# Writing out the routed-expert loop of a two-layer attention and mixture-of-experts kernel, and scattering its results in token order

## The chip, the cores and the metric

The kernel runs on one core of one Trainium2 chip, in one launch. The time is the device time of that core in microseconds (us), lower is better. One core has TensorE (PE in the profile, with its weight loads as PEld), VectorE (DVE), ScalarE (ACT), GpSimd (POOL) and SyncE (SP). Each engine has a sequencer, which also executes register instructions, branches and waits and issues DMAs; where the profile speaks of it, it writes PEq or PEldq, DVEq, ACTq, POOLq, SPq.

## The reference

Input: `x` (16 x 256 tokens of 128 features) and a context of 16 x 1601 rows. Four blocks are added to `x` one after another, each on a layer norm of `x`: an attention with 16 heads over the context, a feed-forward with 16 experts of which each token takes 4, an attention with 2 heads, and at last the block that the change touches:

```
x = hidden.reshape(-1, 128)                       # 4096 tokens
shared = swiglu(x, shared_gate, shared_up, shared_down)
logits = x @ gate_w                               # 32 experts
ids, val = argmax(logits), max(logits)            # ONE expert for each token
xs = (x * sigmoid(val))[argsort(ids)]             # tokens sorted by expert
g, u = grouped_mm(xs, gate_w_e), grouped_mm(xs, up_w_e)
d = grouped_mm(silu(g) * u, down_w_e)             # 128 -> 256 -> 128
out = shared + d[inverse of the sort]
```

## The kernel before, in words

Each stage is a block in which every engine has its own instruction list; a block ends when all five engines have come to its end, and semaphores are then cleared, with one more meeting of all engines. Only the last stages matter here. Tokens lie in SBUF in 32 tiles of 128.

`l1_route` finds each token's expert and its row in an order sorted by expert, in which each expert begins on a new tile of 128 rows. It leaves `position` (the row of each token), `expert_of` (the expert of each tile) and `n_tiles`. There can be up to 63 tiles; with these inputs the trace shows 24 pairs of tiles, so 47 or 48 tiles. `l1_shared` computes the shared expert, while POOL scatters the scaled tokens with 32 indirect DMAs into the DRAM table `sorted_x` (L2256). Both tables, `sorted_x` and `sorted_y`, were filled with zeros in an early stage, `l0_experts`.

`l1_routed` goes through the pairs. Pair i has these steps: SP loads 256 rows (`load`, L2346); PE transposes them (`turn`, L2371) and DVE copies them to `rowsT` (L2431); PE multiplies them with the gate and up weights of the tiles' experts (`up`, L2388), ACT takes the silu (L2418), DVE multiplies (`hid`, L2437); PE transposes the result (`turn_hidden`, L2397), ACT copies it (L2422); PE multiplies with the down weights (`down`, L2406), DVE copies the result to `y` (L2444), and SP stores it to `sorted_y` (L2354). Which expert's weights are read is a register value: PE's sequencer loads two numbers from SBUF ahead of each `up`.

The order on each engine is given by `pipeline`: a hardware loop, each turn of which holds two steps k, and in which each stage runs `lead` pairs ahead, under an `If` on the number of tiles. On PE:

```
pipeline(pe, (0, turn_hidden), (1, up), (2, turn), (0, down))
```

So PE does turn_hidden(k), up(k+1), turn(k+2), down(k). The loop always runs its 14 turns, and 4 more steps are written out behind it; steps past the last pair are skipped branch by branch. The semaphores of this stage start at one (`start_at_one`: POOL raises 13 semaphores, then all engines meet), because the first turns of the loop have waits for buffers that are free.

`l1_gather` fetches each token's result with 32 indirect DMAs on POOL (L2468), one for each tile, in 8 groups of 4; behind each group DVE adds it to `x_sb` (L2476) and SP stores 256 KB to `out` (L2483).

Of the kernel before, what the change touches and what calls it, by code (L numbers as in the profile page):

```python
# [31 lines left out]
ONE = 1  # L32

# [1140 lines left out]
def l0_experts(nc, x_sb, xlnT, w1, b1, w2, weight, ident, ctx, gain, shift, wkv, gk, kT_dram, v_dram, raw_mask,  # L1174
               flag_scratch, flags, tables, cleared, qbd):
# [5 lines left out]
    with ExitStack() as st:  # L1181
        a = Alloc(nc, st)
        hid = a.sb("e_hid", [P, 2, 2, CH])
        zeros = a.sb("e_zeros", [P, 8, E])
# [28 lines left out]
        def _(sp):  # L1213
# [4 lines left out]
            sp.wait_ge(c_sem["consts"], ONE + 2)  # L1218
            with sp.Fori(0, CHUNKS) as c:
                for half in range(2):  # L1220
                    at = sp.snap((c * 2 + half) * KEYS + START[LASTW])

                    sp.wait_ge(c_sem["xn_ready"], ONE + c * 2 + half)
                    sp.dma_start(rows[:, half, :, :], ctx_rows[bass.ds(at, W), :].rearrange(
                        "(t p) e -> p t e", p=P)).then_inc(c_sem[f"loaded{half}"], 16)
                    row = sp.snap(c * (8 * P))
                    sp.dma_start(tables[half][bass.ds(row, 8 * P), :].rearrange("(p t) e -> p t e", p=P),
                                 zeros[:]).then_inc(cleared, 16)
            sp.wait_ge(cleared, 16 * CHUNKS * len(tables))
# [5 lines left out]
        def _(pool):  # L1235
            pool.memset(expo[:], -0.5).then_inc(c_sem["consts"], 1)
            pool.wait_ge(c_sem["consts"], ONE + 1)
            pool.memset(zeros[:], 0.0).then_inc(c_sem["consts"], 1)
            pool.wait_ge(c_sem["consts"], ONE + 2)
            pool.memset(qbd[:], 0.0).then_inc(c_sem["consts"], 1)  # L1240
            pool.wait_ge(c_sem["consts"], ONE + 3)
# [855 lines left out]
def l1_route(nc, xln, xlnT, gate, position, expert_of, n_tiles):  # L2097


    with ExitStack() as st:  # L2100
# [4 lines left out]
        num = a.sb("g_num", [P, E1], I32)  # L2105
# [12 lines left out]
        past = a.sb("g_past", [1, 2 * TP, E1])  # L2118
# [10 lines left out]
        def _(pool):  # L2129
# [4 lines left out]
            pool.wait_ge(consts, 4)  # L2134
# [5 lines left out]
        def _(pe):  # L2140
# [4 lines left out]
            pe.wait_ge(consts, 5)  # L2145
# [13 lines left out]
        def _(dve):  # L2159
# [5 lines left out]
            dve.wait_ge(consts, 5)  # L2165
# [16 lines left out]
            s.mark(dve.tensor_tensor(xln[:], xln[:], score[:].unsqueeze(2).broadcast_to([P, NT, E]), ALU.mult))  # L2182
# [30 lines left out]
            s.mark(dve.tensor_tensor(past[:], end[at][0:1, :].unsqueeze(1).broadcast_to([1, 2 * TP, E1]),  # L2213
# [4 lines left out]
            s.mark(dve.tensor_reduce(tile_expert[:], past[:], AX, ALU.add))  # L2218
# [3 lines left out]
            s.mark(dve.tensor_scalar(expert_of[:], tile_expert[:], float(E1 - 1), None, ALU.min))  # L2222
            s.mark(dve.tensor_tensor(before[cur][:], before[cur][:], ps_r[:], ALU.add))
            s.settle()
            s.mark(dve.tensor_tensor(before[cur][:], before[cur][:], size[:].unsqueeze(1).broadcast_to(full), ALU.add))
            s.settle()
# [8 lines left out]
def l1_shared(nc, x_sb, xlnT, wgu, wd, xln, position, sorted_x, cleared, n_cleared):  # L2235


    with ExitStack() as st:

        sent = Alloc(nc, st).sem("z_sent")  # L2240
# [11 lines left out]
        @block.gpsimd  # L2252
        def _(pool):
            pool.wait_ge(cleared, 16 * n_cleared)
            for t in range(NT):
                pool.indirect_dma_start(sorted_x, bass.IndirectOffsetOnAxis(ap=position[:, t:t + 1], axis=0),  # L2256
                                        xln[:, t, :], None).then_inc(sent, 16)
            pool.wait_ge(sent, 16 * NT)
# [40 lines left out]
def l1_routed(nc, ident, sorted_x, sorted_y, wgu, wd, expert_of, n_tiles):  # L2299

    with ExitStack() as st:
        a = Alloc(nc, st)
        rows = a.sb("x_rows", [P, 2, 2, E])
# [8 lines left out]
        ps_y = a.ps("x_ps_y", [P, 2, E])  # L2312
        sem = {n: a.sem("x_" + n) for n in (
            "loaded0 loaded1 rowsT_ps rowsT_sb gu_ps act_ready hid_ready hidT_ps hidT_sb y_ps y_sb stored0 stored1").split()}
        a.start_at_one()
        block = st.enter_context(nc.Block())

        def first(i):
            return isinstance(i, int) and i == 0

        def pipeline(eng, *stages):

            count = eng.value_load(n_tiles[0:1, 0:1], min_val=NT, max_val=TILES)
            for lead, step in sorted(stages, key=lambda stage: -stage[0]):
                for i in range(lead):
                    step(i, i % 2)
# [6 lines left out]
            for last in range(TP - 4, TP):  # L2333
                for lead, step in stages:
                    if last + lead < TP:
                        with eng.If(count > (last + lead) * 2):
                            step(last + lead, (last + lead) % 2)

        @block.sync
        def _(sp):  # L2340
            def load(i, half):
                row = i * 2 * P if isinstance(i, int) else sp.snap(i * 2 * P)

                if not first(i):
                    sp.wait_ge(sem["rowsT_ps"], ONE + i - 1)
                sp.dma_start(rows[:, half, :, :], sorted_x[bass.ds(row, 2 * P), :].rearrange(  # L2346
                    "(t p) e -> p t e", p=P)).then_inc(sem[f"loaded{half}"], 16)

            def store(i, half):
                row, y_at = i * 2 * P, ONE + i + 1  # L2350
                if not isinstance(i, int):
                    row, y_at = sp.snap(row), sp.snap(y_at)
                sp.wait_ge(sem["y_sb"], y_at)
                sp.dma_start(sorted_y[bass.ds(row, 2 * P), :].rearrange("(t p) e -> p t e", p=P),  # L2354
                             y[:, half, :, :]).then_inc(sem[f"stored{half}"], 16)
            pipeline(sp, (3, load), (0, store))

        @block.tensor
        def _(pe):
            experts = [[pe.alloc_register(f"x_expert{half}{t}") for t in range(2)] for half in range(2)]  # L2360

# [4 lines left out]
            def turn(i, half):  # L2366
                pe.wait_ge(sem[f"loaded{half}"], ONE + (i - half) * 8 + 16)
                if not first(i):
                    pe.wait_ge(sem["rowsT_sb"], ONE + i)
                for t in range(2):  # L2370
                    mm = pe.transpose(ps_t[:, t, :], rows[:, half, t, :], ident[:])  # L2371
                mm.then_inc(sem["rowsT_ps"], 1)

            def expert(half, t):
                return nc.s_assert_within(pe.snap(experts[half][t]), 0, E1 - 1, skip_runtime_bounds_check_because=(
                    "loaded with these bounds"))

            def up(i, half):
                for t in range(2):
                    pe.reg_mov(experts[half][t], pe.value_load(expert_of[0:1, bass.ds(i * 2 + t, 1)], min_val=0,  # L2380
                                                               max_val=E1 - 1))
                e = [expert(half, t) for t in range(2)]
                pe.wait_ge(sem["rowsT_sb"], ONE + i + 1)

                if not first(i):
                    pe.wait_ge(sem["hid_ready"], ONE + i - 1)
                for t in range(2):
                    mm = pe.matmul(ps_gu[half][:, t, :], rowsT[:, half, t, :],  # L2388
# [271 lines left out]
```

## Time and profile before

| | us |
|---|---|
| median of 3 runs (2164.11 to 2168.99) | 2166.72 |
| the profiled execution, its own time | 2166.84 |
| its span, first to last instruction | 2165.1 |
| shared expert and scatter, 1896.0 to 1951.6 | 55.6 |
| routed pairs, first `up` to last `y`, 1960.7 to 2107.9 | 147.2 |
| last `y` to the first gather, 2107.9 to 2117.7 | 9.8 |
| gather, add and store, to the end | 47.4 |

The stages are cut by the time at which an instruction of them begins or ends. A row of a view gives the engine, the source line, the operation, output<-inputs and the count; then the busy time and the idle time ahead of it with what ended it. "Issue" is idle time for which the profile shows no wait: there the sequencer was occupied with something that isn't counted as busy.

### The profile page before, as it was taken

How to read it: one execution, taken by the hardware profiler on the slowest of the kernel's cores; microseconds unless marked ns; L12 is line 12 of the kernel's file. 1: busy time of each engine (PE TensorE's matmuls, PEld its weight loads, DVE VectorE, ACT ScalarE, POOL GpSimd, SP SyncE). 2: the span in 40 equal slices, each digit the busy share in tenths (PEclk: the TensorE clock that was granted, in tenths of full speed). 3: DMA queues.
4: the chain of work that ended last, by engine and by line, in shares of the span. 5: the costliest groups of instructions: out<-in, count | busy, mean ns of one | idle time of the engine just before them, and what ended most of it. 6: DMA issues, size and time to landing. Idle time of an engine off the chain costs nothing. (4 is left out here: it accounts for less than half of the span.)

```text
span 2165.1 us, 37832 instructions
## 1 busy us (share of the span) xinstructions
PE 1653.8 (76%) x10928; PEld 1062.0 (49%) x10929; DVE 1066.5 (49%) x3463; ACT 865.3 (40%) x1269; POOL 307.2 (14%) x534
## 2 busy tenths in 40 slices
PE   1339999989999991589999999954499992386660
PEld 1114444444444440467777777744378882343430
DVE  5337666667667662334444444445356664621221
ACT  2225555555555551234444444423344441131110
POOL 1021111112111110010000000013200001050005
PEclk9569999999999996579999999976699996597995
DMA  2324334323433403001101110100011116011112
GB/s 75 72 53 63 50 55 61 54 44 61 59 50 55 63 11 93 1 35 49 44 34 48 44 44 34 48 11 0 6 52 41 43 39 233 0 39 34 44 39 78
DMA packets 89518, 105.87 MB, mean 49 GB/s; under 512 B 12116, under 2 KB 71670, under 8 KB 87286
## 3 DMA queue, kind: packets, MB, share of 16 engines
q1 hardware_dynamic: 76278, 87.99, 18.9%
q10 hardware_dynamic: 11008, 11.54, 1.6%
q0 software_dynamic: 2048, 4.20, 0.6%
q8 instruction: 78, 1.28, 0.3%
q14 instruction: 106, 0.87, 0.2%
HBM read 70.15 MB, written 33.55 MB: 48 GB/s over the span
## 5 line engine op out<-in xcount | busy, mean ns | idle before, releaser
L938 DVE CUSTOM_DVE_ANT_0 masked<-ps_s,mask_bf 128x512 bf16<-128x512 f32 x512 | 344.7, 689 | 147.7 <-PE ps_s L615 125.7
L1450 DVE SCALAR_TENSOR_TENSOR x_sb<-e_ps_y,weight,x_sb 128x128 f32 x512 | 144.2, 344 | 281.9 <-PE e_ps_y L1268 281.9
L1268 PEld LDWEIGHTS e_ps_y<-w,e_hid 128*128 128x128 f32 x2048 | 248.2, 192 | 57.4 <-issue 34.4
L615 PE MATMUL ps_s<-k_st,q_st 128*128 128x512 bf16 x512 | 196.9, 385 | 87.9 <-issue 44.9
L1268 PE MATMUL e_ps_y<-w,e_hid 128*128 128x128 f32 x2048 | 249.3, 275 | 0.0
L1368 ACT ACTIVATE e_hid<-e_ps_h,b 128x512 f32<-128x512 f32 x256 | 173.9, 687 | 165.1 <-PE e_ps_h L1255 159.7
L1255 PE MATMUL e_ps_h<-xlnT,w 128*128 x448 | 210.8, 593 | 0.0
L639 PE MATMUL ps_p<-q_st,k_st 128*128 128x256 bf16 x1048 | 201.1, 274 | 0.0
L827 ACT ACTIVATE probsT<-ps_p 128x1024 f32<-128x1024 f32 x130 | 133.2, 1024 | 96.8 <-PE ps_p L639 96.0
L827 ACT ACTIVATE xln<-ps_p 128x1024 f32<-128x1024 f32 x132 | 135.2, 1025 | 81.8 <-PE ps_p L639 81.0
L639 PEld LDWEIGHTS ps_p<-q_st,k_st 128*128 128x128 bf16 x1048 | 103.0, 98 | 85.2 <-issue 1.3
L615 PEld LDWEIGHTS ps_s<-k_st,q_st 128*128 128x128 bf16 x512 | 49.9, 97 | 171.2 <-DVE m_win L938 95.1
L635 PE MATMUL ps_p<-maskT,ident_bf 128*128 128x512 bf16 x320 | 121.6, 380 | 0.0
L212 PE MATMUL ln_pt<-ident,xln 128*128 128x128 f32 x96 | 22.7, 422 | 120.4 <-DVE xln L169 106.8
L1255 PEld LDWEIGHTS e_ps_h<-xlnT,w 128*128 128x128 f32 x448 | 76.5, 191 | 53.5 <-issue 53.5
L2021 DVE CUSTOM_DVE_ANT_0 b_scores<-b_ps_s,b_neg 128x768 f32<-128x768 f32 x64 | 61.1, 954 | 76.2 <-PE b_ps_s L1902 76.2
L821 ACT ACTIVATE q_st<-ps_p 3x1024 bf16<-3x1024 f32 x65 | 66.0, 1015 | 75.9 <-PE ps_p L626 75.7
L2388 PE MATMUL x_ps_gu<-wgu,x_rowsT 128*128 x96 | 56.4, 717 | 37.5 <-issue 36.5
L648 PE MATMUL ps_o<-xln,v 128*9 128x256 f32 x1056 | 82.7, 381 | 0.2 <-issue 0.2
L648 PE MATMUL ps_o<-probsT,v 128*9 128x256 f32 x1056 | 82.6, 385 | 0.0
L1901 PE MATMUL b_ps_s<-b_kT,qbd 128*128 128x512 f32 x128 | 66.9, 605 | 17.8 <-DMA b_kT<-kT_scratch 17.8
L212 PEld LDWEIGHTS ln_pt<-ident,xln 128*128 128x128 f32 x96 | 17.8, 219 | 124.5 <-DVE xln L169 111.4
(327 smaller groups left out, 2651.5 us busy)
## 6 DMA issues: line engine op xcount, KB each, us to landing
k_st<-k_parts SPq DMA_DIRECT2D x128, 128.0 KB
k_parts<-key_parts SPq DMA_DIRECT2D x16, 384.0 KB, 2.7
q_st<-q_parts SPq DMA_DIRECT2D x32, 192.0 KB
ctx_sb<-in_ctx SPq DMA_DIRECT2D x17, 256.0 KB, 19.4
e_rows<-in_ctx SPq DMA_DIRECT2D x16, 256.0 KB, 2.8
sorted_x<-e_zeros SPq DMA_DIRECT2D x8, 512.0 KB
sorted_y<-e_zeros SPq DMA_DIRECT2D x8, 512.0 KB
v_scratch<-e_v_out ACTq DMA_DIRECT2D x16, 256.0 KB, 2.0
```

What stands on the lines that cost most here:

```text
L615: pe.matmul(ps_s[j % 2][:], q_st[:, half, h, t * P:(t + 1) * P], k_st[:, half, h, :], start=True, stop=True).then_inc(sem["s_ps"], 1)
L635: pe.matmul(bank, ident_bf[:], mask[:, k, :].unsqueeze(1).broadcast_to([P, 2, S]), start=True, stop=False)
L639: mm = pe.matmul(bank[:, c, :], k_st[:, half, h, k * P:(k + 1) * P], q_st[:, half, h, :], start=False, stop=(c == 1))
L648: mm = pe.matmul(ps_o[32 * i:32 * i + DV, quad % 2, :], v[:, half, k, h, :], probsT[quad % 2][:, k, i, :], start=(k == 0), stop=(k == KT - 1),
L821: act.activation(q_st[SHIFTED, half, 4 * quad:4 * quad + 4, :], ps_p[step % 2][SHIFTED].rearrange("p a (h q) -> p (a h) q", q=S), ACT.Copy ...
L827: act.activation(probsT[quad % 2][:, k].rearrange("p (a h) q -> p a (h q)", a=2), ps_p[step % 2][:], ACT.Exp, scale=SCALE0).then_inc(sem[" ...
L938: dve.tensor_tensor_reduce(masked[:, j % 2, :], ps_s[j % 2][:], mask_bf[:, j // 4, wi, :], 1.0, NO_MAX, ALU.add, ALU.max, m_win[:, c:c + 1 ...
L1255: mm = pe.matmul(ps_h[e % 2][:, half, :], w1[:, e, half * P:(half + 1) * P], xlnT[:, bass.ds(c * CH, CH)], start=True, stop=True)
L1268: mm = pe.matmul(ps_y[e % 2][:, t, :], hid[:, e % 2, half, t * P:(t + 1) * P], w2[:, e, half, :], start=(half == 0), stop=(half == 1))
L1368: act.activation(hid[:, e % 2, half, :], ps_h[e % 2][:, half, :], ACT.Gelu, bias=b1[:, e, half:half + 1]).then_inc(h_sb, 1)
L1450: dve.scalar_tensor_tensor(x_t, ps_y[e % 2][:, t, :], w_t, x_t, ALU.mult, ALU.add).then_inc(y_added, 1)
L1901: pe.matmul(ps_s[n % 2][:, 0:W], q, kT[:, half, :], start=True, stop=True)
```

## The change

Routed stage: the hardware loop is gone. All 32 steps stand written out in the instruction lists; pairs 0 to 15 always exist and have no `If`, pairs from 16 on have one each, and steps 16 to 31 lie in blocks of four under one more `If`, so that steps 24 to 31 are passed with two branches. The semaphores start at zero. `up` runs two pairs ahead and `turn` three. `l1_route` packs the two experts of a pair into one number, and PE loads one number for the next pair between the two tiles of `up`. SP loads into six row buffers instead of two, in the SBUF of `xln`.

Results: each row of `sorted_x` is 136 numbers wide instead of 128, and carries its token's number behind the features. Unused rows carry 4096. `sorted_y` and its clearing are gone. POOL scatters each tile of `y` by these numbers to `token_y` in DRAM, in token order, with two indirect DMAs for each pair; rows with 4096 are out of bounds and left out. At the end ACT reads `token_y` in order with 8 plain DMAs of 256 KB; add and store stay as they were.

Around it: the layer norm writes to a new tile `sent` (128 x 32 x 136), `l1_route` has one more copy (8 numbers for each token and tile) and one more operation on 32 numbers, and the clearing writes rows of 136 to one table instead of rows of 128 to two.

```
-            with eng.Fori(0, TP // 2 - 2) as j:
-                for half in range(2):
-                    for lead, step in stages:
-                        i = j * 2 + half + lead
-                        with eng.If(count > i * 2):
-                            step(i, (half + lead) % 2)
+            def turn(k):
+                for lead, step in stages:
+                    i = k + lead
+                    if 0 <= i < SURE:
+                        step(i)
+                    elif SURE <= i < TP:
+                        with eng.If(count > i * 2):
+                            step(i)
+            for k in range(-max(lead for lead, step in stages), SURE):
+                turn(k)
+            for k in range(SURE, TP, 4):
+                with eng.If(count > k * 2):
+                    for more in range(4):
+                        turn(k + more)
...
+            def fetch_experts(i):
+                pair = pe.value_load(expert_pairs[0:1, i:i + 1], min_val=0, max_val=E1 * E1 - 1)
+                pe.reg_mov(experts[i % 4][0], pair % E1)
+                pe.reg_mov(experts[i % 4][1], pair // E1)
...
                 for t in range(2):
-                    mm = pe.matmul(ps_gu[half][:, t, :], rowsT[:, half, t, :],
+                    mm = pe.matmul(ps_gu[i % 2][:, t, :], rowsT[:, i % 2, t, :],
                                    wgu[:, bass.ds(e[t], 1), :].rearrange("p o c -> p (o c)"), start=True, stop=True)
+                    if t == 0 and i + 1 < TP:
+                        fetch_experts(i + 1)
...
-            pipeline(pe, (0, turn_hidden), (1, up), (2, turn), (0, down))
+            fetch_experts(0)
+            pipeline(pe, (0, turn_hidden), (2, up), (3, turn), (0, down))
...
-            pipeline(act, (0, down), (1, up))
+            pipeline(act, (0, down), (2, up))
...
-            pipeline(dve, (2, turn), (1, up), (0, down))
+            pipeline(dve, (3, turn), (2, up), (0, down))
...
+            def store(i):
+                pool.wait_ge(sem["y_sb"], i + 1)
+                for t in range(2):
+                    token = rows[:, i % DEPTH, t, E:E + 1].bitcast(U32)
+                    pool.indirect_dma_start(token_y, bass.IndirectOffsetOnAxis(ap=token, axis=0), y[:, i % 2, t, :],
+                                            None, bounds_check=NT * P - 1, oob_is_err=False).then_inc(stored[i % 2], 16)
+            pipeline(pool, (0, store))
...
-            for t in range(NT):
-                pool.indirect_dma_start(got[:, t, :], None, sorted_y, bass.IndirectOffsetOnAxis(
-                    ap=position[:, t:t + 1], axis=0)).then_inc(fetched[t // per], 16)
+            for g in range(GROUPS):
+                act.dma_start(got[:, part(g), :], token_y[g * per * P:(g + 1) * per * P, :].rearrange(
+                    "(t p) e -> p t e", p=P)).then_inc(fetched[g], 16)
```

## Rows read from the trace of the kernel before

**Rows 1.** The page: busy time of each engine, share of the span, instructions.

```profile
PE 1653.8 (76%) x10928; PEld 1062.0 (49%) x10929; DVE 1066.5 (49%) x3463; ACT 865.3 (40%) x1269; POOL 307.2 (14%) x534
```

**Rows 2.** Busy time by window: length, busy of PE, PEld, DVE, ACT, POOL, clock, DMA.

```profile
1896.00:1951.60 55.60, 46.63 (x192) 26.81 (x192) 15.87 (x24) 18.95 (x24) 30.91 (x32) 0.95 0.11 38
...
1960.70:2107.90 147.20, 101.68 (x428) 61.69 (x428) 33.72 (x70) 28.66 (x48) 0.00 (x0) 0.90 0.14 39
2107.90:2117.60 9.70, 0.00 (x0) 0.00 (x0) 0.00 (x0) 0.00 (x0) 0.00 (x0) 0.60 0.06 17
2117.60:2165.10 47.50, 0.00 (x0) 0.00 (x0) 5.64 (x8) 0.00 (x0) 31.77 (x32) 0.50 0.31 89
```

**Rows 3.** Waits from 1950 to 2166: who waited for whom, total, times, longest.

```profile
PE x_ps_gu L2388 <- issue: 36.5, 23, 1.8
...
PE x_ps_h L2397 <- DVE x_hid L2437: 7.6, 18, 1.5
```

**Rows 4.** Timeline of one step: start, duration, engine, line, operation.

```profile
1987.00 1.98 PE L2388 MATMUL x_ps_gu<-wgu,x_rowsT 128*128 x4 [1.42 <-issue]
...
1988.82 0.38 PE L2371 MATMUL x_ps_t<-ident,x_rows 128*128 128x128 f32 x2
...
1989.02 0.60 ACT L2418 ACTIVATE x_act_g<-x_ps_gu 128x512 f32<-128x512 f32 x1 [2.80 <-PE x_ps_gu L2388]
1989.03 1.06 PE L2406 MATMUL x_ps_y<-wd,x_hidT 128*128 x8
1989.23 0.42 DVE L2431 COPY x_rowsT<-x_ps_t 128x256 f32<-128x256 f32 x1 [4.03 <-PE x_ps_t L2371]
1989.64 0.69 DVE L2437 TENSOR_TENSOR x_hid<-x_act_g,x_ps_gu 128x512 f32<-128x512 f32 x1
...
1990.46 0.65 PE L2397 MATMUL x_ps_h<-ident,x_hid 128*128 128x128 f32 x4 [0.37 <-DVE x_hid L2437]
...
1992.90 2.98 PE L2388 MATMUL x_ps_gu<-wgu,x_rowsT 128*128 x4 [1.78 <-issue]
```

**Rows 5.** Sequencer instructions of line 2380, the load of expert numbers: min/median/max ns.

```profile
L2380 PEldq FUSED_REGOPS  x118: 42/118/167, 1959.4 to 2100.9; - x118
L2380 PEldq TENSOR_LOAD <-expert_of x48: 297/304/576, 1959.1 to 2100.0; - x48
```

**Rows 6.** Branches of PE behind the last pair, lines 2331 (2107 to 2117) and 2336.

```profile
L2331 PEldq COMPARE_BRANCH  x16: 202/202/208, 2107.1 to 2112.1; - x16
```

```profile
L2336 PEldq COMPARE_BRANCH  x13: 202/208/339, 2112.6 to 2115.9; - x13
```

**Rows 7.** Timeline of the tail: last y, first gather, first add, a longer gather.

```profile
2107.44 0.42 DVE L2444 COPY x_y<-x_ps_y 128x256 f32<-128x256 f32 x1 [2.44 <-PE x_ps_y L2406]
...
2117.67 0.98 POOL L2468 DMA_INDIRECT xln<-sorted_y,position  x1 [180.41 <-PEq L2457]
...
2123.91 0.69 DVE L2476 TENSOR_TENSOR x_sb<-x_sb,xln 128x512 f32<-128x512 f32 x1 [16.05 <-DMA xln<-sorted_y,position]
2123.97 1.45 POOL L2468 DMA_INDIRECT xln<-sorted_y,position  x1 [0.30 <-issue]
```

**Rows 8.** Lines 2256 (scatter) and 2468 (gather): ns each, and us to landing.

```profile
L2256 POOL DMA_INDIRECT sorted_x<-xln,position x32: 954/959/1207, 1896.9 to 1936.3; - x32
...
DMA to landing us min/median/max: 2.2/2.2/2.5
```

```profile
L2468 POOL DMA_INDIRECT xln<-sorted_y,position x32: 940/945/1453, 2117.7 to 2157.9; - x32
```

**Rows 9.** DMA from 2117 to 2166, SP's queue: packets, MB, share of 16 engines.

```profile
q1 hardware_dynamic: 4224, 2.10, 14.6%
```

**Rows 10.** A stage that is written out: window 1575 to 1777, and its instruction queue (1590 to 1780).

```profile
1575.00:1777.00 202.00, 199.72 (x1337) 164.08 (x1336) 123.85 (x330) 88.87 (x191) 0.00 (x0) 1.00 0.16 42
```

```profile
q8 instruction: 10, 0.16, 0.3%
```

**Rows 11.** SP's waits from 1950 to 2166: the meeting of start_at_one.

```profile
SPq L46 <- PEq L46: 1.2, 1, 1.2
```

More of the change, by code:

```diff
@@ L2094, with l1_route @@
 SLOTS = 2 * TP * P
[L2097 removed]
+def l1_route(nc, sent, spare, xlnT, gate, position, expert_pairs, n_tiles):
     with ExitStack() as st:
@@ L2312, in l1_routed @@
         ps_y = a.ps("x_ps_y", [P, 2, E])
+        loaded = [a.sem(f"x_loaded{n}") for n in range(DEPTH)]
+        stored = [a.sem(f"x_stored{half}") for half in range(2)]
         sem = {n: a.sem("x_" + n) for n in (
-            "loaded0 loaded1 rowsT_ps rowsT_sb gu_ps act_ready hid_ready hidT_ps hidT_sb y_ps y_sb stored0 stored1").split()}
-        a.start_at_one()
+            "rowsT_ps rowsT_sb gu_ps act_ready hid_ready hidT_ps hidT_sb y_ps y_sb").split()}
         block = st.enter_context(nc.Block())
-        def first(i):
-            return isinstance(i, int) and i == 0
@@ L2339, in _, with await_stored @@
+            for k in range(-max(lead for lead, step in stages), SURE):
[4 more added lines that the diff above has]
+                        turn(k + more)
+        def await_stored(eng, i):
+            eng.wait_ge(stored[i % 2], 32 * (i // 2 + 1))
         @block.sync
         def _(sp):
[L2341 to L2356, printed above, removed]
+            def load(i):
+                if i >= DEPTH:
+                    await_stored(sp, i - DEPTH)
+                sp.dma_start(rows[:, i % DEPTH, :, :], sorted_x[i * 2 * P:(i + 1) * 2 * P, :].rearrange(
+                    "(t p) e -> p t e", p=P)).then_inc(loaded[i % DEPTH], 16)
@@ L2358, in _ @@
+            pipeline(sp, (0, load))
         @block.tensor
         def _(pe):
-            experts = [[pe.alloc_register(f"x_expert{half}{t}") for t in range(2)] for half in range(2)]
+            experts = [[pe.alloc_register(f"x_expert{n}{t}") for t in range(2)] for n in range(4)]
             for registers in experts:
@@ L2364, in _, with expert @@
                     pe.reg_mov(register, 0)
[L2366 to L2369, printed above, removed]
+            def fetch_experts(i):
+                pair = pe.value_load(expert_pairs[0:1, i:i + 1], min_val=0, max_val=E1 * E1 - 1)
+                pe.reg_mov(experts[i % 4][0], pair % E1)
+                pe.reg_mov(experts[i % 4][1], pair // E1)
+            def expert(i, t):
+                return nc.s_assert_within(pe.snap(experts[i % 4][t]), 0, E1 - 1, skip_runtime_bounds_check_because=(
+                    "the loaded pair is bounded"))
@@ L2370, in turn @@
+            def turn(i):
+                pe.wait_ge(loaded[i % DEPTH], 16 * (i // DEPTH + 1))
+                pe.wait_ge(sem["rowsT_sb"], i)
                 for t in range(2):
-                    mm = pe.transpose(ps_t[:, t, :], rows[:, half, t, :], ident[:])
+                    mm = pe.transpose(ps_t[:, t, :], rows[:, i % DEPTH, t, 0:E], ident[:])
                 mm.then_inc(sem["rowsT_ps"], 1)
-            def expert(half, t):
-                return nc.s_assert_within(pe.snap(experts[half][t]), 0, E1 - 1, skip_runtime_bounds_check_because=(
-                    "loaded with these bounds"))
@@ L2378, in up @@
-            def up(i, half):
-                for t in range(2):
[L2380 to L2387, printed above, removed]
-                    mm = pe.matmul(ps_gu[half][:, t, :], rowsT[:, half, t, :],
+            def up(i):
+                e = [expert(i, t) for t in range(2)]
+                pe.wait_ge(sem["rowsT_sb"], i + 1)
+                if i >= 2:
+                    pe.wait_ge(sem["hid_ready"], i - 1)
+                for t in range(2):
+                    mm = pe.matmul(ps_gu[i % 2][:, t, :], rowsT[:, i % 2, t, :],
```

177 lines of the change are left out of this document (93 added, 84 removed).

## Prediction

> **What bounds the kernel now.** I read the page first: PE is busy for 76% of the span and no other engine for half of it [rows 1]. That is a mean over stages with different limits and says little here, since the change touches only what lies behind 1950 us. So the second view is busy time by window [rows 2]. In the stage of the routed pairs PE is busy 101.7 of 147.2 us at a clock of 0.90, DVE 33.7, ACT 28.7, POOL nothing. In the last 47.5 us PE does nothing and POOL is busy 31.8 us. Between them lie 9.7 us in which no engine is busy at all. The three together are 204 us, and each has a limit of its own.
>
> Third, the waits say what fills PE's idle time in the pairs: `up` (L2388) stood 36.5 us behind "issue", 23 times, at most 1.8 us each, and `turn_hidden` 7.6 us behind DVE's `hid` [rows 3]. The timeline of one step shows why the two are one chain [rows 4]. `up` starts at 1987.00; ACT takes the silu at 1989.02 and DVE multiplies from 1989.64 to 1990.33; `turn_hidden` follows at 1990.46, having waited 0.37; then PE is idle for 1.78 and the next `up` starts at 1992.90. A step is the chain matmul, silu, product, transpose, register work, matmul: 5.9 us here, 147.2 / 24 = 6.1 on average. The register work is the load of two expert numbers, 0.30 us each at the median, with arithmetic of 0.12 around them [rows 5]; it can't start before the wait ahead of it on PE's sequencer has ended.
>
> The last part is read from the tail [rows 7]: the last `y` is copied at 2107.44 to 2107.86, the first gather starts at 2117.67, and the first add at 2123.91. In between, PE passes 16 + 13 branches at 0.20 and more each, until 2116.1 [rows 6]; the gather's record names PE's queue as what it waited for. Then 32 gathers of 0.945 us with 0.30 between them [rows 8] pace everything: 32 x 1.25 = 40 us.
>
> **The change part by part.** *Around the stage.* `l1_route`, where DVE's operations follow each other, gets a copy of 256 elements for each partition and one operation on 32. The copy of 128x256 took 0.42 [rows 4], which bounds each from above; I take 0.5 together (0.2 to 0.8). The wider rows in layer norm and scatter keep their element counts but for 8 in 136. POOL's 32 scatters end at 1937, 14 us ahead of their stage's end [rows 2, 8], so 6% more bytes stay hidden; without that cover it would be 2 us. The clearing halves its bytes in a stage far ahead, on a queue that nobody waits for there: nothing, and at worst a third small fill on POOL. `start_at_one` goes: 1.2 us for SP [rows 11], on the path, since SP's first load comes behind it. The first experts are loaded before the first rows arrive instead of behind `turn`: about 1 us. Sum of this part: -1.7.
>
> *The pairs.* With `up` two pairs ahead, `hid` of pair k is made a whole step before `turn_hidden(k)` asks for it, so the 0.37 goes and the sequencer is no longer held there. What is left on PE is its own work. Starts in [rows 4] give 1.82 for `up` and 0.21 for `turn`; `down` is 1.06 and `turn_hidden` 0.65 long, and where other matmuls follow at once about 0.17 of each is overlap (`turn` lasts 0.38 and is followed after 0.21). So 1.82 + 0.21 + 0.89 + 0.48 = 3.4 us. Is anything else slower? DVE: 0.42 + 0.69 + 0.42 = 1.5. ACT: 2 x 0.60 = 1.2. POOL, new here: two scatters at 0.96 with 0.30 between, 2.5 [rows 8]; it has 0.9 us to spare. `down(k)` waits for ACT's copy of `turn_hidden(k)`, which is covered by `up(k+2)`, and `up` waits for DVE's copy behind `turn`, covered by `down` and `turn_hidden`. The buffer of `y(k)` must be stored by `y(k+2)`: 0.1 + 2.5 + 2.2 - 1 = 3.8 us against 6.8. SP waits for the same stores before it loads a row buffer again, six pairs on; a store is four steps old by then.
>
> PE's sequencer is the close one. The idle 1.42 to 1.78 and the 0.65 of transposes ahead of it hold two loads and their arithmetic, an `If` and two waits: about 0.75 for a load with its arithmetic. Now there is one load, and two divisions at 0.12 more: about 1 us. It stands between the two tiles of `up`, whose first half keeps PE occupied for 0.9. Beside it are some 12 register operations and waits at 0.1 and the dispatch of 36 instructions; with 1 us for the latter (an estimate, no row shows it alone) the sequencer needs about 3.2, just under PE's 3.4. From pair 16 on four branches are added, 0.1 to 0.2 each: about 3.8. So I take 3.4 for 14 steps and 3.8 for 7.
>
> The sum from first `up` to last `y`: the first two steps at the low clock with the copy behind each `turn` exposed, 4 each, 8; then 14 x 3.4 + 7 x 3.8 = 74; then the last `up` and `down` 2.7 and two pairs without cover, transposes, ACT, `down` at 2.4 each, and the copy 0.4: 8. Together 90 in place of 147.2: -57.
>
> *The tail*, 2107.9 to 2165.1 = 57.2 before. PE's 29 branches become two, so the stage ends when the last scatter has landed: 1.3 for the first, 2.2 from the start of the second, 0.1: 3.6 behind the last `y`. Meeting, clearing, next block: 1.0 (PE's last branch to the first gather took 1.5). Then ACT's DMAs. A packet of 512 bytes took 0.146 x 16 x 49 us / 4224 = 27 ns [rows 9], so 4096 of them on 16 engines take 6.9 us; reading and writing 13.9. With 1.5 until the first bytes, 0.9 for the last to land and 1.6 for the end as before, 18. The adds are 0.7 each and hide. 22.6 in place of 57.2: -34.6.
>
> Sum: 2165.1 - 1.7 - 57 - 34.6 = 2071.8 for the span. The profiled execution's own time is 1.7 above its span and within 0.1% of the median, so the time is 2073.5, say **2074 us**.
>
> *A rule on written-out code.* A stage whose PE code is written out shows 10 packets on the instruction queue of PE, 0.3% of 16 x 190 us, so 0.9 us each, while PE is busy 199.7 of 202 us at full clock [rows 10]: no fetch shows. The Trainium skill, Runtime: NRT & Kernel Launch, section Instruction fetch mechanics, says that instructions come in blocks of 256, the next one during the current, and that a taken branch out of the window forces a fetch before execution goes on. By the first half of it the sum stands as it is; by the second the two branches at the end may each wait for a block, which 3.6 us of scatter cover.
>
> *A rule on POOL.* The gather at 2123.97, just behind an add at 2123.91 whose inputs both lie in SBUF, took 1.45 in place of 0.945 [rows 7, 8]. The Trainium skill, SBUF — State Buffer, section Who interferes with whom, says that a copy of VectorE in a two-port mode locks GpSimd out. Whether the copies of `rowsT` and `y` out of PSUM do so no row shows; if each held up a scatter for its 0.42, POOL's step would be 3.4, as long as PE's, and the sum would grow by some 2 us.
>
> **The rivals.** *The sequencer is the bound.* If dispatch costs twice what I take, or the load stays exposed between the tiles, a step is 4.3 or more: 21 x 0.8 = +17, **2091**. For it: 36.5 us of issue [rows 3]. Against: the work per step is halved, and it lies beside matmuls. *POOL is the bound.* With 1.45 for each scatter, as beside DVE, a step of POOL is 3.5 and hides; if the bounds check and the missing rows make it 2.1, it is 4.8: 24 x 1.1 = +27, **2101**. It decides from 1.5 each. *Instruction blocks stall PE.* About 60 instructions a step make 6 blocks; at 0.9 to 2 us each +5 to +12, **2083**; against it [rows 10]. *Slower than before.* The wait for a free `y` buffer takes the place of the old chain. Two steps can't be shorter than 3 us and the landing of a scatter. The rest of the change is worth 36 us, so it gets slower from a step of 7.6, a landing of 12 us; at 13 us a step is 8.1: 24 x (8.1 - 7.6), **2179**. The same kind of DMA lands in 2.2 to 2.5 [rows 8]. *Half of it.* The stage is faster, but the reads in order bring little, because the stores of `out` bound the end as well: +12, **2086**. Against: they took 27 ns a packet and stood idle between groups.
>
> **How the numbers follow.** My forecast 0.60, the sequencer 0.18, POOL 0.07, blocks 0.07, the stores 0.05, slower 0.03. The forecast's own range is 2064 (3.4 in every step, fill 6, tail 2 shorter) to 2084 (clock 0.90 as before, 21 x 0.35 more; fill 2 longer). The range that holds 8 in 10 reaches on to the rivals of PE's side: 2063 to 2098. About 0.2% (4 us) is what a measurement can tell from no change; every case but one lies far beyond it: faster 0.96, same 0.01, slower 0.03.
>
> **What would show it.** Right: issue ahead of `up` nearly gone, `up` starting every 3.4 to 3.9 us at a clock near 1.0, the stage about 90 us, the first ACT read about 5 us behind the last `y`, the end 18 behind that. Wrong: POOL busy nearly without pause, or DVE's `y` copy waiting for a store; idle "issue" ahead of `up`'s second tile; an instruction packet at the start of each gap; a clock that stays at half.

## The result, and the profile after

The changed kernel takes 2073.39 us, the median of 4 runs (2071.95 to 2077.69); the kernel before took 2167.22 beside it (2164.11 to 2168.99). The ratio is 0.9572 with a 95% interval of 0.9553 to 0.9591. The forecast was 2074. The profiled execution's own time is 2071.95 and its span 2070.2, against 2166.84 and 2165.1.

The page's line of busy times, to be read against [rows 1]: PE and POOL have moved by 36 and 15 us, the span by 95.

```profile
PE   1618.0 (78%) x10831; PEld 1054.0 (51%) x10929; DVE 1067.4 (52%) x3465; ACT 864.9 (42%) x1269; POOL 322.1 (16%) x552
```

Busy time by window, as in [rows 2]: the shared stage, first `up` to last `y`, last `y` to the first read, that read to the end, and last the 21 steps in the middle of the pairs.

```profile
1894.00:1949.20 55.20, 46.48 (x192) 26.81 (x192) 15.85 (x24) 18.95 (x24) 30.86 (x32) 0.95 0.12 40
1955.50:2042.50 87.00, 83.84 (x430) 55.46 (x430) 34.10 (x71) 28.66 (x48) 44.42 (x46) 0.95 0.21 56
2042.50:2052.60 10.10, 0.00 (x0) 0.00 (x0) 0.00 (x0) 0.00 (x0) 2.75 (x3) 0.66 0.06 16
2052.60:2070.20 17.60, 0.00 (x0) 0.00 (x0) 5.54 (x8) 0.00 (x0) 0.00 (x0) 0.50 0.82 239
1964.90:2034.10 69.20, 69.20 (x379) 47.48 (x379) 30.33 (x64) 24.94 (x42) 39.24 (x40) 1.00 0.23 62
```

The pairs take 87.0 us in place of 147.2. In their middle PE is busy for 69.20 of 69.20 us at full clock, 3.30 a step: what is left is PE's own work. The tail is 27.7 in place of 57.2. The first `up` starts at 1955.5, not 1960.7. So -60.2, -29.5 and -5.2 make the -94.9 of the span.

Among PE's waits in this stretch there is no "issue" ahead of `up` and no wait of `turn_hidden` for `hid` any more (36.5 and 7.6 in [rows 3]); `up` waits only in the fill, three times, 1.4 us in all, for DVE's copy `rowsT`. The largest are engines that wait for work, which costs nothing.

```profile
POOL token_y L2463 <- DVE x_y L2454: 55.7, 22, 34.5
DVE x_rowsT L2441 <- PE x_ps_t L2384: 52.4, 24, 5.8
...
PE x_ps_t L2384 <- DMA xln<-sorted_x: 5.9, 1, 5.9
```

The timeline of one late step, with four `If`s in it, answers to [rows 4]. `up` starts at 2007.96 and the next at 2011.22; `turn_hidden` follows `down` with no wait, since its `hid` was made a step earlier.

```profile
2007.96 1.88 PE L2393 MATMUL x_ps_gu<-wgu,x_rowsT 128*128 x4
...
2009.04 0.98 POOL L2463 DMA_INDIRECT token_y<-x_y,xln  x1 [1.00 <-DVE x_y L2454]
...
2009.68 0.38 PE L2384 MATMUL x_ps_t<-ident,xln 128*128 128x128 f32 x2
...
2009.89 1.06 PE L2413 MATMUL x_ps_y<-wd,x_hidT 128*128 x8
...
2010.32 0.98 POOL L2463 DMA_INDIRECT token_y<-x_y,xln  x1 [0.30 <-issue]
2010.51 0.69 DVE L2447 TENSOR_TENSOR x_hid<-x_act_g,x_ps_gu 128x512 f32<-128x512 f32 x1
...
2010.79 0.60 PE L2404 MATMUL x_ps_h<-ident,x_hid 128*128 128x128 f32 x4
```

The timeline of the tail, against [rows 7]. The last `y` is copied behind 2.35 us of idle time of DVE, put down to its buffer; but its `down` ended only at 2041.67, so the buffer itself cost 0.4. The last scatter starts at 2044.88; from there 7.7 us pass until ACT's first read.

```profile
2040.44 1.23 PE L2413 MATMUL x_ps_y<-wd,x_hidT 128*128 x8 [0.77 <-ACT x_hidT L2432]
...
2042.05 0.42 DVE L2454 COPY x_y<-x_ps_y 128x256 f32<-128x256 f32 x1 [2.35 <-DMA token_y<-x_y,xln]
...
2044.88 0.98 POOL L2463 DMA_INDIRECT token_y<-x_y,xln  x1 [0.30 <-issue]
2052.60 4.63 ACTq L2486 DMA_DIRECT2D xln<-token_y  x7
2055.54 1.50 DVE L2493 TENSOR_TENSOR x_sb<-x_sb,xln 128x512 f32<-128x512 f32 x2 [13.07 <-DMA xln<-token_y]
```

What stands in those 7.7 us is shown only by the instructions of the block's own line (L2314), where each engine closes the block: a DRAIN of 3983 ns on POOL, which begins when the last scatter has landed. The other engines were through 3 us and more before.

```profile
L2314 DVEq DRAIN  x1: 55/55/55, 2042.5 to 2042.5; - x1
L2314 PEldq DRAIN  x1: 72/72/72, 2044.5 to 2044.5; - x1
...
L2314 POOLq DRAIN  x1: 3983/3983/3983, 2047.7 to 2047.7; - x1
```

Two rows by source line belong to rivals: the scatters of `y`, and PE's branches out of the outer `If`s.

```profile
L2463 POOL DMA_INDIRECT token_y<-x_y,xln x48: 980/982/994, 1969.5 to 2044.9; - x48
...
DMA to landing us min/median/max: 2.1/2.4/3.4
```

```profile
L2348 PEldq COMPARE_BRANCH  x4: 65/201/2992, 2016.1 to 2041.4; - x4
```

The last row holds two branches that were not taken (0.065 us each) and the two that skip steps 24 to 31 (0.34 and 2.99).

### The profile page after: what moved, and what is told of

Same layout as the page of the kernel before. It is cut to its first block and busy times, and to the rows that moved or that the text cites. A ratio compares the mean times of both kernels' runs of the same rounds, so it can differ in the third digit from the quotient of the medians.

```text
span 2070.2 us, 36886 instructions
## 1 busy us (share of the span) xinstructions
PE 1618.0 (78%) x10831; PEld 1054.0 (51%) x10929; DVE 1067.4 (52%) x3465; ACT 864.9 (42%) x1269; POOL 322.1 (16%) x552
## 5 line engine op out<-in xcount | busy, mean ns | idle before, releaser
L617 PE MATMUL ps_s<-k_st,q_st 128*128 128x512 bf16 x416 | 160.5, 386 | 87.5 <-issue 46.9
L637 PE MATMUL ps_p<-mask_kept,ident_bf 128*128 128x512 bf16 x204 | 78.8, 386 | 0.0
L214 PE MATMUL ln_pt<-ident,xln 128*128 128x128 f32 x64 | 14.4, 403 | 82.0 <-DVE xln L171 72.3
L552 POOL TENSOR_TENSOR a_passed<-a_zeros 128x1 f32<-128x1 f32 x64 | 12.4, 193 | 397.7 <-DVE neg_m L962 285.0
```

The costliest lines, as they stand in the source:

```text
L617: pe.matmul(ps_s[j % 2][:], q_st[:, half, h, t * P:(t + 1) * P], k_st[:, half, h, :], start=True, stop=True).then_inc(sem["s_ps"], 1)
L637: pe.matmul(bank, ident_bf[:], mask[:, k, :].unsqueeze(1).broadcast_to([P, 2, S]), start=True, stop=False)
```

## The experiments

Times are medians of 4 runs. "Stage" is first `up` to last `y` in the profiled execution, "tail" is from there to the end; the changed kernel has 87.0 and 27.7 (87.3 and 27.7 in its second profile, `after_again`). The stages ahead are the same code in the changed kernel and in nine of these, and yet the last add of the shared stage ended between 1946.4 and 1955.3 us in their profiles. So a few us of a total can be spread from there, and stage and tail say more than totals do.

| run | us | ratio to before (95%) | stage | tail |
|---|---|---|---|---|
| changed | 2073.39 | 0.9572 (0.9553 to 0.9591) | 87.0 | 27.7 |
| after_again | 2072.80 | 0.9556 (0.9524 to 0.9589) | 87.3 | 27.7 |
| loads_ahead | 2076.23 | 0.9571 (0.9543 to 0.9598) | 90.1 | 27.6 |
| lead_one | 2082.65 | 0.9601 (0.9572 to 0.9630) | 99.2 | 28.5 |
| lead_one_loads_ahead | 2121.12 | 0.9778 (0.9750 to 0.9806) | 135.6 | 29.4 |
| before_unrolled | 2147.93 | 0.9904 (0.9874 to 0.9934) | 132.2 | 54.4 |
| old_tail | 2097.80 | 0.9672 (0.9652 to 0.9693) | 86.3 | 52.9 |
| fused_end | 2066.89 | 0.9529 (0.9513 to 0.9544) | 87.7 | 22.9 |
| flat_ifs | 2071.40 | 0.9556 (0.9536 to 0.9577) | 85.7 | 27.0 |
| early_rows | 2066.71 | 0.9532 (0.9492 to 0.9573) | 85.9 | 21.8 |
| depth5 | 2091.78 | 0.9649 (0.9631 to 0.9667) | 105.2 | 28.2 |
| depth4 | 2195.23 | 1.0108 (1.0073 to 1.0142) | 207.2 | 27.3 |
| extra_scatters | 2117.90 | 0.9761 (0.9729 to 0.9792) | 124.1 | 36.1 |

**What broke the chain: the lead, the loads, or writing out?** Four kernels.

```
lead_one
-            pipeline(pe, (0, turn_hidden), (2, up), (3, turn), (0, down))
+            pipeline(pe, (0, turn_hidden), (1, up), (2, turn), (0, down))
(ACT and DVE likewise)
```

> The changed kernel with its leads put back to those of before on PE, ACT and DVE: up runs one pair ahead, turn two. Everything else stays: written out, one load for a pair between the tiles, new result path. If the second step of lead is what broke the chain, the chain up, silu, product, transpose, up comes back without its register work: 3.4 from the start of up to the end of hid, 0.1, 0.5 for the transposes, so a step of 4.0 to 4.1 in place of 3.27, some 22 x 0.8 = 18 us, 2091. If the gain came from writing out and from the halved register work alone, a step stays near 3.3 and the time near 2073.

```
loads_ahead
             def fetch_experts(i):
-                pair = pe.value_load(expert_pairs[0:1, i:i + 1], ...)
-                pe.reg_mov(experts[i % 4][0], pair % E1)
-                pe.reg_mov(experts[i % 4][1], pair // E1)
+                for t in range(2):
+                    pair = pe.value_load(expert_pairs[0:1, i:i + 1], ...)
+                    pe.reg_mov(experts[i % 4][t], pair // E1 if t else pair % E1)
             def up(i):
+                fetch_experts(i)
...
-                    if t == 0 and i + 1 < TP:
-                        fetch_experts(i + 1)
```

> The changed kernel, leads kept, with two loads for a pair (the pair number is loaded twice and divided once each) directly ahead of up, where the kernel before had them. That is one load more for PE's sequencer and none of it between the tiles. If the sequencer has 0.7 us to spare in each step and runs ahead of PE, as its wait for rowsT in the changed kernel says, the time grows by 0 to 0.3 us a step, so 2074 to 2081. If register work ahead of up is always exposed, whatever the lead, it is 2 x 0.55 us a step, 24 x 1.1 = 26 us: 2099.

The third kernel has both edits:

> Both edits: up one pair ahead and two loads ahead of up. If the register work costs only where the sequencer has just been held by the wait for hid, it now stands in the chain and costs its full 1.1 us a step on top of lead_one: step 5.1 to 5.2, 24 x 1.9 = 45 us, 2118. If the two edits simply add up, it is lead_one plus loads_ahead, 2092 to 2099.

```
before_unrolled (the kernel before)
-            with eng.Fori(0, TP // 2 - 2) as j:
-                for half in range(2):
-                    for lead, step in stages:
-                        i = j * 2 + half + lead
-                        with eng.If(count > i * 2):
-                            step(i, (half + lead) % 2)
-            for last in range(TP - 4, TP):
+            for last in range(TP):
```

> The kernel before with its hardware loop written out as 32 steps, each stage under its If as it was; leads, loads, row buffers and result path as before. If the chain with the register work bounds the step, only the loop's index arithmetic goes: step from 5.9 to about 5.3, 24 x 0.6 = 14 us less, 2153. If writing out is the larger part of the gain, a step falls to 4.3 or less and the time to 2128 or less. If writing out costs by instruction blocks, the time is above 2160.

Each edit alone costs little, +12.2 and +3.1 us of stage; together they cost 48.6. So they don't add up: two loads ahead of `up` hide while the sequencer runs ahead of PE, and a lead of one costs only a short chain while no load stands in it. With both, the chain of [rows 4] is back, register work included. The waits of lead_one_loads_ahead show both of its links:

```profile
PE x_ps_gu L2394 <- issue: 29.2, 23, 1.4
...
PE x_ps_h L2403 <- DVE x_hid L2445: 7.0, 20, 1.1
```

and one of its steps shows them in place: `turn_hidden` waits 0.30, the next `up` stands 1.30 behind it, 5.35 us after the last one.

```profile
1989.64 1.98 PE L2394 MATMUL x_ps_gu<-wgu,x_rowsT 128*128 x4 [1.22 <-issue]
...
1993.04 0.66 PE L2403 MATMUL x_ps_h<-ident,x_hid 128*128 128x128 f32 x4 [0.30 <-DVE x_hid L2445]
...
1994.99 1.98 PE L2394 MATMUL x_ps_gu<-wgu,x_rowsT 128*128 x4 [1.30 <-issue]
```

In lead_one, `turn_hidden` waits the same 0.30 and `up` follows 0.5 behind it. Its step is 3.8, where I expected 4.0 to 4.1 (from the start of `up` to the end of `hid` it is 3.3 and not 3.4), so the stage grew by 12 us and the time by 9, not by 18. Here is the timeline:

```profile
1990.14 0.66 PE L2404 MATMUL x_ps_h<-ident,x_hid 128*128 128x128 f32 x4 [0.30 <-DVE x_hid L2447]
1990.64 1.91 PE L2393 MATMUL x_ps_gu<-wgu,x_rowsT 128*128 x4
...
1994.45 1.95 PE L2393 MATMUL x_ps_gu<-wgu,x_rowsT 128*128 x4
```

Writing out alone took 15 us off the stage of before (147.2 to 132.2) and 3 off its tail; I expected 14 in all, and it was 21 (2168.66 to 2147.93). PE's idle "issue" ahead of `up` fell from 36.5 to 26.4 us:

```profile
PE x_ps_gu L2382 <- issue: 26.4, 23, 1.7
```

Of the stage's 60 us, then, 15 belong to writing out and 45 to taking the chain with its loads apart. Either of the other two edits does that for the most part: with lead_one_loads_ahead at 135.6, a lead of two alone brings 45 (loads_ahead, 90.1) and one load between the tiles alone 36 (lead_one, 99.2). The six row buffers and POOL's scatters were not tested by themselves; before_unrolled (132.2) is without them and lead_one_loads_ahead has them, so with the chain in place they gained the stage nothing.

**The result path.** In old_tail SP stores `y` in order and POOL gathers at the end, as in the kernel before.

```
+            def store(i):
+                sp.wait_ge(sem["y_sb"], i + 1)
+                sp.dma_start(sorted_y[i * 2 * P:(i + 1) * 2 * P, :]..., y[:, i % 2, :, :])...
+            pipeline(sp, (DEPTH - 1, load), (0, store))
-            pipeline(pool, (0, store))
...
-            l1_sum(nc, x_sb, xln, token_y, out)
+            l1_gather(nc, x_sb, xln, position, sorted_y, out)
```

> The changed kernel with the result path of before: SP stores y of each pair in order to sorted_y (which is filled with zeros early, as before), and 32 indirect DMAs on POOL fetch each token's result at the end. Stage of the pairs and row width as changed; SP loads a row buffer again once PE has transposed it. If the gain of the tail comes from the gathers (32 x 1.25 us) against 8 plain reads, the tail from last y to the end is 47.4 + about 3.5, against 27.7 in the changed kernel, so +22 to +25 us: 2097. If most of the tail's gain came from PE's skipped branches (6 to 8 us) and the rest is equal, it is +0 to +6: 2079 at most.

24.4 us slower, all of it in the tail (52.9 against 27.7); the stage is 0.7 shorter. From last `y` to the first gather it takes 4.0 us and not 9.8 as in [rows 2]: this part of the old tail was PE's branches. (With no indirect DMA in the block of the pairs, POOL's DRAIN there took 0.034 us.) So of the tail's 29.5, 25 came from the reads in order and some 4 to 5 from the skipped branches.

**POOL's drain.** fused_end puts reads, adds and stores into the block of the pairs.

```
             pipeline(act, (0, down), (2, up))
+            count = act.value_load(n_tiles[0:1, 0:1], ...)
+            act.wait_ge(stored[0], (count + 3) // 4 * 32)
+            act.wait_ge(stored[1], (count + 1) // 4 * 32)
+            for g in range(GROUPS):
+                act.dma_start(got[:, part(g), :], token_y[...]...).then_inc(fetched[g], 16)
(the adds behind DVE's pipeline, the stores behind SP's, no wait at the end of POOL's)
```

> The changed kernel with reads, adds and stores of the end in the same block as the pairs: ACT waits for the scatters itself and issues the 8 reads, so they stand behind no drain of POOL and no meeting of the engines. Last y to first read is 10.1 us in the changed kernel, of which 5.0 to 5.5 is to the landing of the last scatter. If POOL's drain of 3.98 us is a cost of closing the block and not unfinished traffic, the first read comes some 0.3 us behind the landing and the time falls by 4.0 to 5.0: 2068.5 to 2069.5. If the drain waits for writes that really are unfinished and that the reads must queue behind, the reads only take longer and the time stays within 1 us of 2073.4.

The windows of its last `y` to first read and of the reads:

```profile
2044.58:2050.00 5.42, 0.00 (x0) 0.00 (x0) 0.00 (x0) 0.00 (x0) 2.74 (x3) 0.74 0.11 29
2050.00:2067.50 17.50, 0.00 (x0) 0.00 (x0) 5.54 (x8) 0.00 (x0) 0.00 (x0) 0.50 0.82 240
```

The first read comes 5.4 us behind the last `y` in place of 10.1, and the reads take as long as before: so the drain is a cost of closing the block, and nothing that the reads have to wait for. Its own DRAIN row is below. It is recorded from 2046.0, while POOL's scatters still ran; the last one ended at 2047.92 and the drain at 2051.99, 2.0 us after the first read had been issued.

```profile
L2314 POOLq DRAIN  x1: 6012/6012/6012, 2046.0 to 2046.0; - x1
```

The tail gained 4.8; the median fell by 6.5, and the rest isn't in this part of the trace.

**The outer `If`s.**

```
-            for k in range(SURE, TP, 4):
-                with eng.If(count > k * 2):
-                    for more in range(4):
-                        turn(k + more)
+            for k in range(SURE, TP):
+                turn(k)
```

> The changed kernel without the outer If for each four steps: every stage of every step from 16 on has only its own If, so at the end PE passes 8 x 4 skipped branches, 32 x 0.2 = 6.5 us behind its last down, and the other engines theirs. The changed kernel's first read comes 10.1 us behind the last y, bound by POOL's scatters and drain. If PE's branches lie beside them the time grows by 0 to 1 us: 2073.4 to 2074.4. If POOL's own 8 skipped branches, 0.2 each, stand ahead of its wait but the scatters' landing (2.2 us) covers them, nothing more. If the outer Ifs matter in themselves, the tail grows by 3 us or more.

No loss: 2071.40 against 2073.39 and 2072.80, with overlapping intervals. PE passes its skipped branches until 2047.2, and POOL's drain of 3.98 ends at 2049.7, so they lie beside it:

```profile
L2314 POOLq DRAIN  x1: 3983/3983/3983, 2045.7 to 2045.7; - x1
L2314 PEldq DRAIN  x1: 8/8/8, 2047.2 to 2047.2; - x1
```

**How deep the ring of row buffers must be.**

```
-    DEPTH = 6
+    DEPTH = 5        (depth5)
+    DEPTH = 4        (depth4)
```

> The changed kernel with five row buffers in place of six. A buffer is loaded again only when its pair's scatters have landed, because it holds their token numbers. From a load's start to the landing of that pair's second scatter I read about 2.3 us for the load, three steps of lead, then down, y, two scatters and landing: some 8.3 us outside the lead, over 6 - 3 = 3 steps it is 2.8 us and hides under a step of 3.27. With five buffers it is over 2 steps: 4.15 us a step, 21 x 0.9 = +18 us, 2092. If a store is long over when the ring comes round, as I wrote in the prediction (four steps old), the time stays at 2073.

> The changed kernel with four row buffers. With five, two steps took 8.5 us together: load, turn, three steps of lead, y, scatters, landing, next load form a ring of some 8.5 us beyond the lead, shared by DEPTH - 3 steps. With four it is one step: 8.5 us a step, 20 x (8.5 - 3.3) = +104 us: 2177, slower than the kernel before (2167 to 2170). If the ring only costs what its late landings add (as a fixed wait for a DMA), the loss is about twice that of five buffers, +37: 2110.

With five buffers every second `turn` waits for its rows, and the two steps between take 8.5 us together:

```profile
1989.36 0.44 PE L2384 MATMUL x_ps_t<-ident,xln 128*128 128x128 f32 x2 [1.85 <-DMA xln<-sorted_x]
...
1997.87 0.44 PE L2384 MATMUL x_ps_t<-ident,xln 128*128 128x128 f32 x2 [1.59 <-DMA xln<-sorted_x]
```

With four, each `turn` waits and a step is 9.1 us (9.2 on average). TensorE's granted clock, 0.95 in the changed kernel's stage and 0.98 in that of depth5, is 0.77 here, where PE idles 4 us in each step; its matmuls get slower (127.2 us of them for 83.8). The first two rows are of the timeline, the third is the window of the stage.

```profile
2000.15 0.44 PE L2384 MATMUL x_ps_t<-ident,xln 128*128 128x128 f32 x2 [4.34 <-DMA xln<-sorted_x]
...
2009.26 0.69 PE L2384 MATMUL x_ps_t<-ident,xln 128*128 128x128 f32 x2 [3.83 <-DMA xln<-sorted_x]
```

```profile
1961.54:2168.70 207.16, 127.17 (x430) 82.79 (x430) 34.32 (x71) 28.66 (x48) 44.42 (x46) 0.77 0.09 24
```

The ring's formula gave +18 and +104; measured were +18.4 and +122. The clock explains the rest in kind: `turn` and `down` are part of the ring, and from the start of `turn` to that of the `y` copy it took 2.1 and 2.6 us in two steps of depth4, 1.5 in depth5. No run separates its share. depth4 is slower than the kernel before by 1.1%: this is a mechanism on the other side, which I had not among the rivals.

**What a scatter costs POOL.**

```
-                    pool.indirect_dma_start(token_y, ... ap=token ..., y[:, i % 2, t, :], ...)
+                    for table, n in ((token_y, P), (token_z, P // 2)):
+                        pool.indirect_dma_start(table, ... ap=token[0:n] ..., y[0:n, i % 2, t, :], ...)
```

> The changed kernel with two scatters more for each pair: the first 64 rows of each tile of y go to a second table as well, which nobody reads. If a scatter costs POOL the same whatever its rows (0.98 and 0.30 between), POOL needs 4 x 1.28 = 5.1 us a pair, above PE's 3.27: 21 x 1.85 = 39, and 2 to 5 in the drain, so 2114 to 2118. If it costs by the row, half a scatter takes 0.5 and a pair 4.15 us: 21 x 0.9 = 19 and 2 in the drain, 2094. If POOL were not able to bound the stage, because the scatters only lag behind, nothing.

```profile
L2464 POOL DMA_INDIRECT token_y<-x_y,xln x48: 984/984/995, 1965.0 to 2082.9; - x48
L2464 POOL DMA_INDIRECT token_z<-x_y,xln x48: 912/913/920, 1966.3 to 2084.2; - x48
```

Half the rows cost 0.913 and all cost 0.984, so nearly everything is a price for each DMA. POOL needs 2 x 0.98 + 2 x 0.91 + 4 x 0.30 = 5.0 us a pair and bounds the stage, which grew by 37 us; the tail grew by 8.4. Half of that is the drain, in the same row of the block as above:

```profile
L2314 POOLq DRAIN  x1: 7903/7903/7903, 2086.3 to 2086.3; - x1
```

**A version meant to be faster than both.** early_rows has fused_end and flat_ifs, and also:

```
+        @block.sync                      (in l1_shared)
+        def _(sp):
+            sp.wait_ge(scattered, 16 * NT)
+            for i in range(DEPTH):
+                load_rows(sp, spare, loaded, sorted_x, i)
...
-            await_loads(nc, wgu_loaded, n_wgu)
-            await_loads(nc, wd_loaded, n_wd)
+            (PE waits for both ahead of its first turn)
```

> A version meant to be faster than both: the end in one block with the pairs (as in fused_end), no outer Ifs (as in flat_ifs), SP loads the first six row buffers in the shared expert's stage, once the 32 scatters have landed some 10 us before that stage ends, and the two blocks that only wait for the expert weights are gone (PE waits for them). From the last add of the shared stage to the first turn the changed kernel takes 5.0 us: 2.7 to the first load, 2.3 for the load. If only the meeting of the engines is left there, 1.2 to 1.5 us, that is -3.5, with -4 to -5 of the end and -1 to -2 of the Ifs: 2063 to 2065. If the loads were covered by the two waiting blocks anyway, or the end's gain is noise, 2067 to 2069.

> The changed kernel once more, on this chip, as the measure for the other three: 2073 within 3 us; its early stages differ from execution to execution by a few us, the part behind the shared expert (121.0 us to the end) by less than 1.

It took 2066.71 beside 2072.80 for the changed kernel on the same chip; I expected 2063 to 2065, and fused_end alone, on another chip, had taken 2066.89. The intervals of the two ratios overlap, so their medians alone don't settle it; the trace does for this part: from the last shared add to the end 112.1 us against 121.2, of which 5.9 in the tail, 1.4 in the stage and 1.8 ahead of the first `up`. The last is half of what I expected, because with the rows already there PE's sequencer is late: after the meeting it loads the first pair and the tile count, one behind the other, until 1957.4.

```profile
1953.62 0.69 DVE L2323 TENSOR_TENSOR x_sb<-x_sb,s_ps_y 128x512 f32 x1 [2.33 <-PE s_ps_y L2300]
...
1957.49 0.66 PE L2410 MATMUL x_ps_t<-ident,xln 128*128 128x128 f32 x2 [4.03 <-issue]
```

fused_end is shown faster than the changed kernel by its times: all four (2066.32 to 2069.13) lie below all eight of the changed kernel (2070.52 to 2077.69). Its ratio to before is 0.9544 at most, against 0.9553 at least for the changed kernel in its first measurement; the interval of the second (0.9524 to 0.9589) overlaps it. That early_rows gains on fused_end in total isn't shown.

## Why the prediction was right, and where its terms were not

The forecast of 2074 hit 2073.4, and its mechanism holds. That the total is so close is luck: the pairs were forecast 3 us too long and the part around the stage 3.5 too long, and the tail 5 too short. The lower end of the range isn't the sum of its terms either: 3.4 in every step, a fill of 6 and a tail 2 shorter give 2065 to 2067, not 2064.

*The chain* was read rightly, and lead_one_loads_ahead rebuilds it. But 15 of the stage's 60 us came from writing out alone, which I had given no price of its own. And what I gave to the lead belongs to two things of which one is nearly enough: with the loads out of the chain, the second step of lead is worth 9 to 12 us.

*The step*: "14 x 3.4 + 7 x 3.8 = 74" is the step that failed by most inside the stage; it measured 69.2. Nothing grew by four `If`s a step. Late steps took 3.27 like early ones, and loads_ahead, which puts a further load and its arithmetic on the sequencer in each step, lost 3 us in 24 steps: the sequencer had time to spare. Fill (1955.5 to 1964.9) and drain (2034.1 to 2042.5) took 9.4 and 8.4 and not 8 and 8. Together 87.0 in place of 90.

*The tail*: "Meeting, clearing, next block: 1.0" is the term that was most mis-sized. I took it from PE's last branch to the first gather, which took 1.5 [rows 6, 7], a block in which POOL had issued no DMA. The trace of before did show the missing term, in the block where POOL had scattered 32 tiles:

```profile
L2238 POOLq DRAIN  x1: 2669/2669/2669, 1938.7 to 1938.7; - x1
```

Last `y` to first read was 10.1 and not 4.6. The scatters' landing took 5.0 and not 3.6: in the last steps `y`s came 2.2 us apart and POOL needs 2.57 for two scatters, so it fell behind, and the last `y` itself came 0.4 late for want of a buffer. The drain took 4.0, the meeting 0.9. The 18 us from first read to end measured 17.6 at a DMA share of 0.82; the terms from [rows 9] hold, and the rival in which the stores bound the end was wrong.

*Around the stage*: -1.7 forecast, -5.2 measured. From the last shared add to the first `up` it fell from 9.2 to 6.3, by 2.8 where I had 2.2 for the semaphores and the experts. The other 2.4 lies ahead of that add, the route's extra work included, in stretches whose end moved by 9 us between executions of the same code; I can't attribute it.

*"A store is four steps old by then"* was wrong, and it cost nothing only because DEPTH is 6. The load of pair i + 6 waits for the landing of pair i, and has its turn three steps later; the ring needs 8.5 us and has 3 x 3.27 = 9.8. Two turns in the changed kernel did wait for rows, by their weight loads (PEld), and the `up` steps there are 3.35 and 3.56 long; a load of rows took 2.3 us to land at the median and 3.6 at most. The longer wait:

```profile
1999.60 0.20 PEld L2384 LDWEIGHTS x_ps_t<-ident,xln 128*128 128x128 f32 x2 [0.69 <-DMA xln<-sorted_x]
```

*The rivals.* The sequencer did not bound the step (loads_ahead). POOL did not either, at 0.982 a scatter; extra_scatters shows that it would with twice the DMAs, at 5.0 us a pair. Instruction blocks cost nothing seen: PE is busy without a gap through 21 steps. The wait for a `y` buffer came once, at the last pair, and cost 0.4 us, with landings of 2.4 at the median. *The branch out of the block*: of the two taken on PE (L2348), the first took 0.34 us and the second 2.99 (0.34 and 3.23 in after_again). The long one ended at 2044.4 beside the scatters, so it was covered; in its first 0.8 us one packet of 0.02 MB moved on the instruction queue, which took about 0.9 us. By the rule of the Trainium skill, Runtime: NRT & Kernel Launch, section Instruction fetch mechanics (a taken branch out of the window forces a fetch), the trace agrees for this second branch. *A lock of POOL by DVE's copies* isn't seen: 48 scatters took 0.980 to 0.994, beside two copies out of PSUM in each step. The rule of the Trainium skill, SBUF — State Buffer, section Who interferes with whom, would have needed such copies in a two-port mode, which no row here shows.

## What to carry to other kernels

Register loads cost by where they stand: two a step ahead of `up`, in place of one between its tiles, cost 3 us of stage in all with a lead of two, where the sequencer ran ahead, and 36 with a lead of one, where the wait for `hid` had just held it. Before a buffer ring is called slack, add up its whole loop (load, use, last use, landing, next load) and divide by the steps it may span. A stage that ends in indirect DMAs is longer than its last landing, by the drain of POOL, which issued them (2.7 to 7.9 us here); what needs only the landing should wait for it in the same block.

## What the runs showed of the hardware

POOL's DRAIN at a block's end took time in proportion to the indirect DMAs that POOL had issued in the block: 0.034 us for none (old_tail), 2.67 for 32 (the scatter of tokens, hidden in the shared stage), 3.98 for 48, 7.90 for 96, so 0.082 to 0.083 each. These are blocks in which POOL had nothing left to issue when the DRAIN began. Where it doesn't wait for the landings the row begins while POOL still issues, and is longer: in fused_end it ended 4.07 us behind the last scatter, and in the gather stage of before, 18.28 us long from 2143.4, it ended 2.8 us behind the last of 32 gathers. The rows of the none and of the 32, from old_tail's line 2316 and the changed kernel's line 2248:

```profile
L2316 POOLq DRAIN  x1: 34/34/34, 2045.9 to 2045.9; - x1
```

```profile
L2248 POOLq DRAIN  x1: 2666/2666/2666, 1936.5 to 1936.5; - x1
```

What POOL does in it no trace shows. An indirect DMA cost POOL 0.913 us for 64 rows and 0.984 for 128. And a stage that waits can slow its matmuls too: at 4 us of idle time in a step of 9.1 the granted clock of the stage was 0.77, between its two levels (0.50 and 1.00 in the rows), and the same 430 records of matmuls took half as long again (127.2 us for 83.8).
